# Sharing keys and values between head halves in layer 0, and building layer 1's values once per key

### Which function is being tuned?

```python
# layer 0: 16 query heads, 8 key/value heads (two query heads share one), weights and inputs rounded
q = bit_linear(x, wq).reshape(B, N, Q_HEADS, HEAD_DIM)
k = bit_linear(y, wk).reshape(B, S, KV_HEADS, HEAD_DIM)
v = bit_linear(y, wv).reshape(B, S, KV_HEADS, HEAD_DIM)
...
attn = softmax(einsum('bhgnd,bhsd->bhgns', q, k)); out = einsum('bhgns,bhsd->bhgnd', attn, v)
out = layernorm(out) * ln_gamma + ln_beta; x = x + tanh(g) * bit_linear(out, wo)
# then 8 experts, top 2 of each token: x = x + tanh(g) * sum_e cw[e] * silu(x @ w1[e]) @ w2[e]
# layer 1: 16 query heads and 16 key/value heads, dense weights with biases
energy = einsum('bhqd,bhkd->bhqk', Q, K) * scale; attn = softmax(energy)
x = x + tanh(g) * (einsum('bhqk,bhkd->bhqd', attn, V) @ Wo.T + bo)
# then a feed-forward block whose weights are mixed per batch
```

### What was edited?

- Layer 0: `order` permutes the query columns, the norm's scale and shift and the rows of the output weights, so that the two halves use the same key/value heads. Keys are made once for both halves (two batches a product in place of four), values are 64 columns wide in place of 128, `w0q` has 576 columns in place of 768, and the masks write half as much.
- Layer 1: `values_by_key` makes the values once per key (8 products of 77 keys, four to a bank) at the end of layer 0's attention, ScalarE copies them to `vtok` (room in `vm0`), and 12 DMA issues spread them to their places in `vm1`, which GpSimd has cleared to zero; the 24 products and 8 masks in the expert stage are gone. The transposed context is written once and not four times.
- `LAG` goes from 2 to 1: output products run one step behind the scores. `TURN_O`, `POST_STEP` and `LOOP` follow.
- Clearing the spare columns is for the smaller key tile; `post_scales(0)` and `post_quantised(0)` are called at `POST_STEP + 3` in place of `POST_STEP + 2`, the same step 12 as before.

```diff
-LAG = 2
+LAG = 1
...
-VALUES_AT = {4: (0, 1), 5: (2, 3), 8: (4, 5), 11: (6, 7)}
+RUNS = [(h, c, max(h * NK, c * CH), min((h + 1) * NK, (c + 1) * CH)) for h in range(HG) for c in range(NC)]
+RUNS = [run for run in RUNS if run[2] < run[3]]
...
+        vtok = vm0[0:NK, :, :, :, :].rearrange("s b c g e -> s (b c g e)")[:, 0:B * D].rearrange(
+            "s (b g e) -> s b g e", b=B, g=NGR)
...
+                    n, first, weights = WB // 2, i * WB + a * WB // 2, w0q[:, Z_K:Z_V]
...
+            def context_values(b, ring):
+                wait_read(pe, ("y0T", b // WB))
+                product(("v0", b), ring,
+                        lambda p: [(p[0:CH, c * 64:(c + 1) * 64], y4[:, b, c * CH:(c + 1) * CH],
+                                    w0q[:, Z_V:Z_ALL]) for c in range(NC)])
+
+            def values_by_key(i):
+                wait_read(pe, ("y1T", i))
+                product(("v1", i), "t",
+                        lambda p: [(p[0:NK, k * D:(k + 1) * D], y4[:, b, 0:NK], w1[:, W_V:W_O])
+                                   for k, b in enumerate(batches(i))])
...
                 if i == POST_STEP + 8:
                     for a in range(HALVES):
                         keys(1, a, 1, "t")
+                    values_by_key(0)
                 if i == POST_STEP + 9:
                     turn_experts(0)
+                    values_by_key(1)
...
-                if n in VALUES_AT:
-                    for b in VALUES_AT[n]:
-                        context_values(1, b, "t")
...
+            sp.wait_ge(sem("v1_cleared"), NC)
+            for i in range(WAVES):
+                wait_read(sp, ("v1", i))
+                for h, c, f0, f1 in RUNS:
+                    sp.dma_start(vm1[f0 - c * CH:f1 - c * CH, i * WB:(i + 1) * WB, c, :, h * HD:(h + 1) * HD],
+                                 vtok[f0 - h * NK:f1 - h * NK, i * WB:(i + 1) * WB, :, h * HD:(h + 1) * HD]).then_inc(
+                                     sem(f"spread_values{i}"), 16)
...
+            pool.wait_ge(sem("pv_done"), 3)
+            for c in range(NC):
+                pool.memset(vm1[:, :, c, :, 0:HG * HD], 0.0).then_inc(sem("v1_cleared"), 1)
...
             def turned_context(layer, i):
-                key = (f"y{layer}T", i)
-                move(key, y4[:, i * WB:(i + 1) * WB, 0:KEYS].rearrange("p b (h s) -> p b h s", h=HG),
+                key, n = (f"y{layer}T", i), 1 if layer else HG
+                move(key, y4[:, i * WB:(i + 1) * WB, 0:n * NK].rearrange("p b (h s) -> p b h s", h=n),
...
-                if i == POST_STEP + 2:
+                if i == POST_STEP + 3:
                     post_scales(0)
                     post_quantised(0)
```

More of the change, by code:

```diff
@@ L55 @@
 W_Q, W_K, W_V, W_O, W_ALL = 0, 256, 512, 640, 768
+Z_Q, Z_O, Z_K, Z_V, Z_ALL = 0, 256, 384, 512, 576
 NORMS = ["ctx0", ("q0", 0), ("q0", 1), ("mid0", 0), ("rms0", 0), ("moe", 0), ("mid0", 1), ("rms0", 1), ("moe", 1),
@@ L145, in build @@
         tg = sb("tg", [128, 4])
-        w0q = sb("w0q", [128, W_ALL])
-        w0part = [(W_Q, W_K), (W_K, W_V), (W_V, W_O), (W_O, W_ALL)]
+        w0q = sb("w0q", [128, Z_ALL])
+        w0part = [(Z_Q, Z_O), (Z_O, Z_K), (Z_K, Z_V), (Z_V, Z_ALL)]
         wsum = sb("wsum", [128, 4])
@@ L171, in early_room @@
             return early[0:p, room[0] - n:room[0]]
-        kblk = [early_room(128, HALVES * B * ROOM).rearrange("p (a b s) -> p a b s", a=HALVES, b=B),
-                sb("kblk1", [128, HALVES, B, ROOM])]
+        kblk0 = early_room(128, B * ROOM).rearrange("p (b s) -> p b s", b=B)
+        kblk = [kblk0.unsqueeze(1).to_broadcast([128, HALVES, B, ROOM]), sb("kblk1", [128, HALVES, B, ROOM])]
         y = early_room(NK, B * D).rearrange("p (b d) -> p b d", b=B)
         kraw = early_room(128, WAVES * HALVES * KEYS)
-        w0 = kraw[:, 0:W_ALL]
+        w0 = kraw[:, 0:Z_ALL]
         kraw = kraw.rearrange("p (n s) -> p n s", n=WAVES * HALVES)
-        vm = [sb(f"vm{i}", [CH, B, NC, NGR, VW]) for i in range(2)]
+        vm0 = sb("vm0", [CH, B, NC, SIDES, VW])
+        vm = [vm0[:, :, :, :, :].unsqueeze(3).to_broadcast([CH, B, NC, HALVES, SIDES, VW]),
+              sb("vm1", [CH, NC, B, NGR, VW])[:, :, :, :, :].rearrange("p c b g e -> p b c g e")]
+        vm1 = vm[1]
+        vm[1] = vm1.rearrange("p b c (a r) e -> p b c a r e", a=HALVES)
+        vtok = vm0[0:NK, :, :, :, :].rearrange("s b c g e -> s (b c g e)")[:, 0:B * D].rearrange(
+            "s (b g e) -> s b g e", b=B, g=NGR)
         q2 = sb("q2", [128, HALVES, B * TOK])
@@ L272, in keys @@
             def keys(layer, a, i, ring):
-                weights = w1 if layer else w0q
                 wait_read(pe, (f"y{layer}T", i))
-                col = W_K + 128 * a
+                if layer:
+                    n, first, weights = WB, i * WB, w1[:, W_K + 128 * a:W_K + 128 * (a + 1)]
+                else:
+                    n, first, weights = WB // 2, i * WB + a * WB // 2, w0q[:, Z_K:Z_V]
                 product((f"k{layer}", a, i), ring,
[L277 to L285, removed]
+                        lambda p: [(p[:, 0:n * NK].rearrange("p (b s) -> p b s", b=n), weights,
+                                    y4[:, first:first + n, 0:NK])])
+            def context_values(b, ring):
[8 more added lines that the diff above has]
+                                   for k, b in enumerate(batches(i))])
             def turn_wave(key, src):
@@ L300, in queries, with wait_keys @@
                                         linT[:, w * WT:(w + 1) * WT])])
-            def wait_keys(layer, a, i):
+            def wait_keys(layer, a, b):
                 if layer:
-                    pe.wait_ge(sem("k1_masked"), 2 * i + a + 1)
+                    pe.wait_ge(sem("k1_masked"), 2 * (b // WB) + a + 1)
                 else:
-                    wait_read(pe, ("k0", a, i))
+                    wait_read(pe, ("k0", b % WB // 2, b // WB))
             def scores_for_max(layer, n):
@@ L311, in scores_for_max @@
                 wait_read(pe, (f"q{layer}", b // WB, a))
-                wait_keys(layer, a, b // WB)
+                wait_keys(layer, a, b)
                 product((f"A{layer}", b, a), "a",
@@ L339, in values @@
                     open_bank(pe, key, "o", signalled=False)
-                    wait_read(pe, (f"v{layer}", b))
+                    if layer:
+                        pe.wait_ge(sem(f"spread_values{b // WB}"), 16 * len(RUNS))
+                    else:
+                        wait_read(pe, ("v0", b))
                 wait_read(pe, (f"S{layer}", n))
@@ L345, in values @@
                         ins = pe.matmul(o[64 * r:64 * r + VW, a * TOK:(a + 1) * TOK],
-                                        vm[layer][:, b, c, SIDES * a + r, :],
+                                        vm[layer][:, b, c, a, r, :],
                                         p32[0:CH, n % PRING, r, c * TOK:(c + 1) * TOK],
@@ L376, in post0 @@
                 product(("post0", w), "t",
-                        lambda p: [(p[:, k * TOK:(k + 1) * TOK], linT[:, tokens(b)], w0q[:, W_O:W_ALL])
+                        lambda p: [(p[:, k * TOK:(k + 1) * TOK], linT[:, tokens(b)], w0q[:, Z_O:Z_K])
                                    for k, b in enumerate(batches(w))])
@@ L447, in _ @@
             turn_context(0, 1)
-            context_values(0, 0, "o")
+            context_values(0, "o")
             for n in range(HALVES):
                 scores_for_max(0, n)
-            context_values(0, 1, "o")
+            context_values(1, "o")
             turn_maxima(0, 0)
@@ L457, in beside_layer0 @@
                 if i % 2 == 0 and 2 <= i // 2 + 2 < B:
-                    context_values(0, i // 2 + 2, "t")
+                    context_values(i // 2 + 2, "t")
                 if i == Q0_TURN:
@@ L677, in _ @@
             pool.wait_ge(sem("loaded_const"), 16)
-            for v in vm:
+            for v, n in ((vm0, SIDES), (vm1, NGR)):
                 for c in range(NC):
                     pool.tensor_copy(v[:, :, c, :, HG * HD:VW],
-                                     mv4[:, c, :].unsqueeze(1).unsqueeze(1).to_broadcast([CH, B, NGR, HG])).then_inc(
+                                     mv4[:, c, :].unsqueeze(1).unsqueeze(1).to_broadcast([CH, B, n, HG])).then_inc(
                                          sem("sums_column"), 1)
@@ L720, in turned_context, with values_by_key @@
             def turned_context(layer, i):
-                key = (f"y{layer}T", i)
-                move(key, y4[:, i * WB:(i + 1) * WB, 0:KEYS].rearrange("p b (h s) -> p b h s", h=HG),
+                key, n = (f"y{layer}T", i), 1 if layer else HG
+                move(key, y4[:, i * WB:(i + 1) * WB, 0:n * NK].rearrange("p b (h s) -> p b h s", h=n),
                      bank(key)[:, 0:WB * NK].rearrange("p (b s) -> p b s", b=WB).unsqueeze(2).to_broadcast(
-                         [128, WB, HG, NK]))
+                         [128, WB, n, NK]))
+            def values_by_key(i):
+                key = ("v1", i)
```

(51 more changed lines are left out.)

### What did one profiled run look like?

The page is one execution under the profiler, slowest core; times in us unless marked ns, Lnnn a source line. Parts: engine busy times, 40 slices in busy tenths (PEclk is TensorE's granted clock), DMA queues, the critical chain, the costliest instruction groups (busy, mean ns, idle before and its releaser), DMA issues.

```text
span 250.7 us, 4920 instructions
## 1 busy us (share of the span) xinstructions
PE 226.2 (90%) x1888; PEld 170.1 (68%) x1888; DVE 143.8 (57%) x456; ACT 105.6 (42%) x220; POOL 27.6 (11%) x52
## 2 busy tenths in 40 slices
PE   0897679999998799979999999889999988999895
PEld 0883455777776457657868677656776766899895
DVE  4899793665786572763855353863465417255421
ACT  4466135333466535262426514235344552401353
POOL 0701000000211211010112000030001103012000
PEclk9999999999999889999999999999999999999999
DMA  6999000000000000000000000000000000020011
GB/s 196 380 406 431 18 0 3 0 4 0 3 1 3 0 3 0 0 0 0 4 0 3 0 0 3 0 0 3 1 3 4 0 3 0 0 87 0 3 42 42
DMA packets 5196, 10.29 MB, mean 41 GB/s; under 512 B 830, under 2 KB 4014, under 8 KB 4663
## 3 DMA queue, kind: packets, MB, share of 16 engines
q1 hardware_dynamic: 5175, 10.00, 10.8%
HBM read 9.47 MB, written 0.53 MB: 40 GB/s over the span
## 4 chain that ended last, share of the span: by engine, by line
PE 74%; DVE 13%; ACT 5%; POOL 3%; issue 3%; DMA 2%; ACTq 0%; DVEq 0%; POOLq 0%
PE ps_s L257 17%; PE ps_a L257 14%; PE ps_t L257 11%; PE ps_o L418 9%; PE ps_o L345 9%; PE ps_t L250 6%; PE ps_o L257 3%; PE ps_t L589 3%; POOL rstd L656 2%; DVE mx L1017 2%; DMA mw<-in_ctx 2%; DVE lin L1003 1%; ACT attn L766 1%; DVE st L938 1%; DVE x L1139 1%
## 5 line engine op out<-in xcount | busy, mean ns | idle before, releaser
L786 ACT ACTIVATE p<-ps_s 103x768 f32<-103x768 f32 x32 | 26.0, 812 | 44.3 <-PE ps_s L257 44.3
L1017 DVE TENSOR_REDUCE mx<-ps_a 128x8 f32<-128x616 f32 x32 | 25.6, 799 | 23.7 <-PE ps_a L257 23.3
L418 PEld LDWEIGHTS ps_o<-moe,p 128*128 128x128 f32 x256 | 30.5, 192 | 4.3 <-issue 4.1
L418 PE MATMUL ps_o<-moe,p 128*128 128x128 f32 x256 | 31.3, 275 | 0.3 <-DVE x L1139 0.3
L1139 DVE SCALAR_TENSOR_TENSOR x<-ps_o,cw,x 128x128 f32<-128x128 f32 x64 | 18.0, 344 | 17.7 <-PE ps_o L418 17.6
L345 PE MATMUL ps_o<-p,vm 103*36 103x128 f32 x384 | 27.3, 277 | 0.0
L345 PEld LDWEIGHTS ps_o<-p,vm 103*36 103x36 f32 x384 | 18.8, 112 | 7.6 <-issue 6.9
L655 POOL TENSOR_SCALAR nin<-mv 128x4 f32<-128x4 f32 (+2 forms) x13 | 2.9, 223 | 148.7 <-DVE mv L941 104.1
L917 ACT ACTIVATE q<-ps_o,mb 128x128 f32<-128x128 f32 x32 | 9.1, 368 | 21.6 <-PE ps_o L257 15.0
L805 ACT ACTIVATE p<-ps_s 128x1024 f32<-128x1024 f32 x8 | 8.2, 1024 | 21.3 <-PE ps_s L257 21.3
L257 PE MATMUL ps_a<-linT,moe 128*128 128x512 f32 x32 | 16.8, 651 | 0.0
(11 more groups left out here) (162 smaller groups left out, 367.8 us busy)
## 6 DMA issues: line engine op xcount, KB each, us to landing
tw<-in_tw SPq DMA_DIRECT2D x2, 2048.0 KB, 14.0
moe<-in_moe SPq DMA_DIRECT2D x2, 1024.0 KB, 6.7
x<-in_x SPq DMA_DIRECT2D x1, 512.0 KB, 5.6
base<-in_base SPq DMA_DIRECT2D x2, 256.0 KB, 6.3
attn<-mb_row SPq DMA_DIRECT2D x1, 512.0 KB, 3.5
out<-x SPq DMA_DIRECT2D x8, 64.0 KB, 1.5
mw<-in_w SPq DMA_DIRECT2D x1, 384.0 KB, 4.5
w<-in_w SPq DMA_DIRECT2D x1, 384.0 KB, 5.8
```

Source lines behind the costliest of these rows:

```text
L418: ins = pe.matmul(p[:, k * D:(k + 1) * D], hT[:, n % 2, c, k * TOK:(k + 1) * TOK], moe2[:, n % E0, c, :], start=(c == 0), stop=(c == CK0 - 1))
L786: act.activation(p32[0:CH, n % PRING, :, :], bank(key)[0:CH, :, 0:NC * TOK], ACT.Exp).then_inc(bank_free(key), 1)
L1017: dve.tensor_reduce(mx[:, b % 3, a, :].rearrange("t (r c) -> t r c", r=SIDES)[:, :, 32:32 + HG], bank(key)[:, :, 0:KEYS].rearrange("t r (h ...
```

### How long did it take before?

| | |
|---|---|
| median of 3 runs | 251.52 us (250.67 to 251.63) |
| the profiled execution | 252.76 us, its span 250.7 us |
| TensorE busy (matmul) | 226.2 us, 90% |
| VectorE busy | 143.8 us, 57% |
| ScalarE busy | 105.6 us, 42% |
| GpSimd busy | 27.6 us, 11% |
| mean granted TensorE clock | 0.992 |
| chain that ended last | PE 74%, DVE 13%, ACT 5%, POOL 3%, issue 3%, DMA 2% |

### What was predicted before the run?

VectorE was taken to be the busier engine in layer 0's start, TensorE the limit in most later stages. Savings of 2.7 + 5.2 + 0.8 + 0.5, given as 9 us, led to 242.5 us, between 239 and 247 us.

### What happened to the run time?

Faster: a run takes 3.1% less time than it did.

The kernel after takes 243.35 us (median, 242.58 to 245.09), the kernel before, measured beside it, 251.42 us: a ratio of 0.969, 95% interval 0.964 to 0.975. The profiled execution's own time is 243.04 us with a span of 240.9 us, against 252.76 us and 250.7 us.

A forecast was written before the change was run, and what follows sets the result against it.

The forecast's parts named there:

- main term: Expert stage: 48 value records leave a stage where TensorE is the limit, about 5.2 us saved.
- the start: Layer 0's start: smaller key masks, value masks and quantised weights, nearly all on the path, save 2.5 to 3 us.
- the clock: First expert product: with less idling its half-rate clock may go; half of 1.7 us counted, 0.8 us.
- the room in layer 0's tail: Layer 0's tail: sixteen returning records (1.7 us) fit 2.7 us of TensorE idle time, context copies get shorter; net 0.
- the expert stage: Four blocks of value records, 48 in all, leave this TensorE-limited stage, saving about 5.2 us.
- the shorter lag: Layer 1's end: one step less lag removes no work, but earlier output products find input ready; about 0.5 us.
- the narrower value products: Layer 0's steady steps: narrowing value products below 128 columns is worth nearly nothing, counted as 0.
- The four terms: Savings summed in the forecast: start 2.7, expert stage 5.2, clock 0.8 and shorter lag 0.5 us, given as 9 us.
- the way to a slower kernel: Layer 1's spread: 9,856 small pieces land too late above 0.17 us each; slower kernel given chance 0.06.

The follow-up runs named there:

- the sharing alone: Kernel before with only layer 0's halves sharing keys, 64 value columns and 576 weight columns; lag and layer 1 as before: 249.88 us, 0.991 of the kernel before.

### Why the prediction came out right

The forecast was 242.5 us, between 239 and 247 us, and the kernel takes 243.35 us. It was right by its main term. That it came within 0.9 us was in part luck: the start, the clock and the room in layer 0's tail were counted too high, by 1.3, 0.8 and 0.9 us; the expert stage, the shorter lag and the narrower value products too low, by 0.3, 1 and 0.6 us. (The four terms as written add up to 9.2 us, not 9.)

The main cause of the gain is that 24 value products of layer 1 left the expert stage, which TensorE bounds. With these products alone put back, their results unused and VectorE's masks left out, the kernel took 249.25 us in place of 243.35 us, and the expert stage 71.61 us in place of 66.11 us: 5.5 us, where the forecast counted 5.2 us from four blocks of twelve records. The masks, 4.4 us of VectorE's time in that stage, were worth 0.06 us (71.67 us with them, 71.61 us without), as VectorE was busy only 41 of 72 us there.

That the sixteen records of the new value products would fill idle time in layer 0's tail at no cost was wrong. With the values by key alone on the kernel before, the tail became 0.94 us longer. That it had 2.7 us of TensorE idle did not make room for 1.7 us of work, since the idle time lies in short waits between pieces of a chain. One of the two blocks stands before the transposes of the experts' input, which were ready to go, and put them off by its whole 0.91 us; the other stands before the router, where TensorE used to wait 0.95 us for ScalarE, and cost 0.28 us. This is read from the trace; no run moved the first block into that wait. The whole part, with 5.5 us won and 0.9 us given back, gave 4.8 us (251.48 to 246.70 us).

The start was forecast at 2.5 to 3 us, 2.1 us of it from two key masks of half the elements, nearly all on the path. With the sharing it became about 1.4 us shorter. From VectorE's copy of the transposed input of the queries to the fourth scores it is 1.12 us less (23.43 us before, 22.31 us with the sharing alone). Ahead of that copy, where the weights are quantised, it is about 0.3 us less: from the first scale of the context to the copy 9.30 and 9.39 us in two kernels without the sharing, 8.98 and 9.01 us in two with it. The step that failed is the price and the path of the masks. A mask of four operations fell from 2.11 to 1.47 us only, as one operation takes 0.43 us in place of 0.59 us (the four overlap a little), and 0.27 us of it, taken from these two sizes, does not depend on the elements. And only the second mask was on the path, with 0.63 us: the first had ended 1.0 us before TensorE came to the scores that need it, and its shortening became a wait of VectorE for TensorE. The other 0.5 us are 0.2 us of one value mask and twice 0.15 us of narrower value products. The time of the whole kernel fell by 1.6 us, from 251.48 to 249.88 us.

The Trainium skill has the form of that operation time on the page "VectorE: DVE Perf Modes", section "The TRN2 errata — SBUF-src ops pay a fixed extra latency per instruction": a fixed part and one element per cycle at 0.96 GHz, by which 154 elements fewer save an estimated 0.16 us; the traces agree on the slope, with 0.591 and 0.429 us, but the measured fixed part, 0.27 us, is about twice the page's 0.125 us (120 cycles) for a PSUM source.

Narrower value products, with 64 columns in place of 128, were counted as worth nothing. In layer 0's steady steps they saved 0.15 us a pair of steps with the sharing alone, 5.70 to 5.55 us, about 0.6 us in all, and the shorter lag took the same 0.15 us back: two transposes that stood side by side stand apart with it, and together take 0.14 us more. In the whole change the steady steps of layer 0 are thus as long as before, by two effects and not by none.

The shorter lag was forecast at 0.5 us at layer 1's end. With two steps put back in the kernel after, the kernel took 245.02 us in place of 243.35 us, and the stretch from the last expert product to the first weight mixing 56.48 us in place of 55.03 us. TensorE does no less work there (53.19 us, and 52.75 us with the longer lag); it idles 1.9 us less, as scores now fill a wait for ScalarE that came after all scores before. The place was right and the size was not: 1.45 us. The kernels' times overlap, so the 1.45 us rest on the traces, where the stretch with two steps is 56.48 to 56.54 us in three kernels. In layer 0 the shorter lag is not shown to gain anything: it lost 0.36 us in the start, and from the fourth scores to the first expert product, the longer steady steps included, it won about 0.3 us (an estimate: 44.22 us before, 0.65 us less with the sharing alone, 0.94 us more with the values by key alone, and 44.24 us with all three).

The 0.8 us for the clock did not come from the change. The profiled execution before had TensorE at 1.2 GHz in its first expert product (3.60 us, with a granted clock of 0.50 from 87 to 89 us), the one after did not (1.96 us), but 13 executions of the kernel before on one chip had mean granted clocks of 0.998 to 1.0 in eight cases, with spans of 248.8 to 249.4 us, and of 0.992 or 0.993 in five, with 250.3 to 250.7 us. The kernel after had 1.0 and 0.999 in two executions (240.9 and 240.4 us) and 0.986 in the other two (243.0 and 241.5 us). With a clock of 0.998 or more on both sides the spans are about 8.6 us apart, no less than the 8.1 us between the medians. The clock so makes 1.6 us of the 9.8 us between the two profiled spans, and is not shown to make any of the gain in the median.

The spread, the way to a slower kernel, had a wide margin: the limit was put at 0.17 us a piece of 32 B, and a piece took 8.5 ns of engine time, so that all had landed by 98 us, 58 us ahead of the first use. The Trainium skill, on the page "DMA: Bandwidth & Descriptors", section "Why small descriptors are slow (HBM only)", holds that transfers from SBUF to SBUF do not pay the price of small pieces. This trace bears that out only in so far as a piece is cheap: by the byte, 8.5 ns for 32 B is about six times the 0.084 us of an average packet of the kernel before (10.00 MB in 5,175 packets, mostly loads). No run here moves larger pieces between SBUF tiles to compare with.

The three parts, each done or undone alone, gave 4.8, 1.6 and 1.7 us, and 8.1 us together, as the whole change did. The executions with a mean clock of 0.998 or more alone (two to eight of a kernel), by the middle of their spans, give 4.7, 2.65 and 1.35 us, and 8.7 us together, against 8.6 us for the whole change.

### What carries over to other kernels?

Price a piece of work by the engine that bounds its stage: 24 small products gave 5.5 us, and 4.4 us of masks on the other engine gave nothing. Idle time in a chain of short waits is not room for more work: a block of 0.91 us cost all of it ahead of work that was ready, and 0.28 us where the engine waited anyway. An operation with half the elements is not half as long: take the slope from two shapes in the trace, keep the fixed part, and ask of each operation whether the next engine was waiting for it.

### What did the hardware show that was not expected?

In the same program TensorE's clock falls to 1.2 GHz in some executions and not in others (13 executions of the kernel before had mean granted clocks of 0.998 to 1.0 eight times and of 0.992 or 0.993 five times). The place differs too, in the one execution of each kernel that was profiled: the first expert product in the kernel before, but about 30.2 to 33.6 us in the kernel with layer 1's products put back, and 81 to 84 us in the one with two steps of lag put back. These are windows of the kernel with the products put back, where a clock (the column behind POOL) of 0.50 is 1.2 GHz.

```profile
29.00:30.00 1.00, 0.12 (x3) 0.00 (x0) 0.94 (x2) 0.81 (x1) 0.00 (x0) 1.00 0.00 0
30.00:31.00 1.00, 0.88 (x4) 0.49 (x4) 0.00 (x0) 0.00 (x0) 0.00 (x0) 0.60 0.00 0
31.00:32.00 1.00, 1.00 (x6) 0.60 (x4) 0.39 (x1) 0.00 (x0) 0.00 (x0) 0.50 0.00 0
...
33.00:34.00 1.00, 1.00 (x9) 0.69 (x10) 0.90 (x5) 0.00 (x0) 0.00 (x0) 0.69 0.00 0
```

TensorE was busy 0.12 of the 1.00 us before the fall, while it waited for VectorE. The kernel after has the same code and the same waits up to here, with its clock at 1.00 all the time. The fall cost 1.0 us: the third scores start at 37.12 us in the one and at 36.10 us in the other. One profile of each kernel would put such a difference down to the change.
